# Last attention: one projection each for queries and keys, the sine products written across partition halves, and a moved schedule of the maxima's fold

**Profiler page.** One profiled execution on the slowest core, in us unless ns is written; L12 is line 12 of the kernel. 1 busy time (PEld: TensorE's weight loads), 2 busy tenths in 40 slices (PEclk: granted clock), 3 DMA queues, 4 the chain that ended last, 5 costly groups with the idle time before them and its releaser, 6 DMA issues.

```text
span 3018.1 us, 55793 instructions
## 1 busy us (share of the span) xinstructions
PE 2795.6 (93%) x20844; PEld 1517.9 (50%) x20844; DVE 2248.2 (74%) x4504; ACT 1799.1 (60%) x4753; POOL 1478.3 (49%) x1899
## 2 busy tenths in 40 slices
PE   5878999998997999998897999998999999999997
PEld 4745666665443666665443666665233333333332
DVE  6558988984668989985577666654888888888882
ACT  4326776765324767765334666653476767777776
POOL 4039989884228989896221111112244344344332
PEclk9889999999998999999998999999899999999999
DMA  6711111111000111111101111002434334344230
GB/s 156 171 63 26 26 38 26 32 32 26 22 4 16 28 36 26 38 26 33 31 1 42 42 42 43 29 18 77 136 85 115 102 100 117 86 112 114 76 87 16
DMA packets 165821, 173.55 MB, mean 58 GB/s; under 512 B 22123, under 2 KB 153365, under 8 KB 161045
## 3 DMA queue, kind: packets, MB, share of 16 engines
q1 hardware_dynamic: 156958, 162.66, 20.4%
q10 hardware_dynamic: 8592, 7.31, 0.8%
HBM read 85.27 MB, written 55.31 MB: 47 GB/s over the span
## 4 chain that ended last, share of the span: by engine, by line
PE 78%; DVE 8%; ACT 7%; issue 4%; POOL 3%; DMA 1%; ACTq 0%; POOLq 0%; SPq 0%; DVEq 0%
PE ps L1780 8%; PE ps L1770 8%; PE ps L104 7%; PE ps L1714 7%; PE ps L568 6%; PE ps L617 4%; PE ps L603 4%; PE ps L635 4%; PE ps L595 3%; PE ps L581 3%; PE ps L870 3%; PE ps L880 3%; PE ps L889 3%; PE ps L1113 2%; ACT l_pm L658 2%
## 5 line engine op out<-in xcount | busy, mean ns | idle before, releaser
L1963 DVE TENSOR_REDUCE h_mx<-ps 128x1 f32<-128x512 f32 x1024 | 647.9, 682 | 87.4 <-PE ps L1714 86.8
L1897 ACT ACTIVATE h_pt<-ps 128x512 f32<-128x512 f32 x1024 | 548.9, 601 | 203.1 <-PE ps L1770 201.5
L658 ACT ACTIVATE l_pm<-ps,l_nmx 128x128 f32<-128x128 f32 x1024 | 360.6, 378 | 204.8 <-DVE l_nmx L738 204.7
L1714 PE MATMUL ps<-h_ks,h_qs 75*128 75x512 bf16 x1024 | 396.1, 389 | 10.8 <-DVE h_mx L1963 5.1
L1770 PE MATMUL ps<-h_qs,h_ks 75*128 75x512 bf16 x1024 | 387.0, 383 | 2.9 <-ACT h_pt L1897 2.6
L543 POOL TENSOR_TENSOR l_t<-l_t 128x1024 f32<-128x1024 f32 x128 | 302.6, 2364 | 49.4 <-DVE l_t L729 49.3
L507 POOL TENSOR_TENSOR l_pm<-l_pm,l_rc 128x1024 f32<-128x1024 f32 x128 | 243.1, 1899 | 118.0 <-DVE l_rc L755 116.4
L568 PE MATMUL ps<-l_wq,R 128*128 128x512 f32 x512 | 248.9, 611 | 29.2 <-DVE l_t L729 29.1
L1780 PE MATMUL ps<-h_pt,h_va 128*32 128x512 f32 x2048 | 272.5, 604 | 0.0
L536 POOL TENSOR_TENSOR l_t<-l_t,l_inv 128x1024 f32<-128x1024 f32 x128 | 243.7, 1904 | 0.0
L1770 PEld LDWEIGHTS ps<-h_qs,h_ks 75*128 75x128 bf16 x1024 | 98.5, 97 | 283.4 <-ACT h_pt L1897 182.1
(11 more groups left out here) (215 smaller groups left out, 5776.7 us busy)
## 6 DMA issues: line engine op xcount, KB each, us to landing
qk_scratch<-h_part SPq DMA_DIRECT2D x96, 384.0 KB, 3.5
h_qs<-qk_scratch SPq DMA_DIRECT2D x16, 1152.0 KB
h_ks<-qk_scratch SPq DMA_DIRECT2D x16, 1152.0 KB
c_w<-in_taps SPq DMA_DIRECT2D x16, 1024.0 KB, 7.5
l_vs<-l_vt SPq DMA_DIRECT2D x32, 512.0 KB, 5.8
l_vs<-l_vt SPq DMA_DIRECT2D x32, 384.0 KB, 3.7
a_xin<-in_x SPq DMA_DIRECT2D x16, 256.0 KB, 5.7
s_scratch<-m_s ACTq DMA_DIRECT2D x16, 256.0 KB, 4.1
```

The costliest lines, as they stand in the source:

```text
L658: ins = a.e.activation(self.PM[:, k, w8, :], ps[:, 4 + half, 128 * (w8 % 4):128 * (w8 % 4) + 128], ACT.Exp, bias=self.nmx[:, k, w8:w8 + 1] ...
L1714: pe.e.matmul(self.k.ps[:, at % 3, :], self.QS[k][:, h, 128 * qt:128 * qt + 128], self.KS[k][:, h, :], start=True, stop=True).then_inc(sel ...
L1897: a.e.activation(self.PT[:, key % 2, j, n, :], ps[:, 3 + at % 3, :], ACT.Exp, scale=1.0 / math.sqrt(8.0)).then_inc(self.exp, 1)
L1963: v.e.tensor_reduce(self.mx[:, b % 2, u:u + 1], self.k.ps[:, at % 3, :], AX, ALU.max, negate=True).then_inc(self.maxed, 1)
```

**Timings so far.**

| | before |
|---|---|
| median of 3 runs | 3019.41 us |
| the profiled execution's own time | 3019.95 us |
| its span | 3018.1 us |
| TensorE matmul busy | 2795.6 us (93%) |
| VectorE busy | 2248.2 us (74%) |
| ScalarE busy | 1799.1 us (60%) |
| GpSimd busy | 1478.3 us (49%) |
| 2400 to 2600 us: TensorE, VectorE, ScalarE, GpSimd busy | 195.75, 168.62, 142.20, 78.74 us |
| 2400 to 2600 us: granted TensorE clock | 1.00 |
| projections of queries and keys (L1699), matmul instructions | 128 of 633 ns, two to a projection |
| their products with the tables (L1947) | 64 of 750 ns |

**Computes.**

```python
def apply_rope(x, rope):
    x1, x2 = (x[..., ::2], x[..., 1::2])
    cos = rope[..., ::2]
    sin = rope[..., 1::2]
    return jnp.concatenate([x1 * cos - x2 * sin, x1 * sin + x2 * cos], axis=-1)
B, N, _ = x.shape                      # 16, 512, 128
H, hd = (NUM_HEADS, HEAD_DIM)          # 16, 8
rope = build_rope_matrix(hd, N)

def proj(W, bias):
    y = x @ W.T + bias
    return y.reshape(B, N, H, hd).transpose(0, 2, 1, 3)
q = apply_rope(proj(Wq, bq), rope)
k = apply_rope(proj(Wk, bk), rope)
v = apply_rope(proj(Wv, bv), rope)
scores = jnp.einsum('bhqd,bhkd->bhqk', q, k) / math.sqrt(hd)
probs = jax.nn.softmax(scores, axis=-1)
out = jnp.einsum('bhqk,bhkd->bhqd', probs, v)
out = apply_rope(out, -rope)
out = out.transpose(0, 2, 1, 3).reshape(B, N, DIM)
return out @ Wo.T + bo
```

**Patch.** Queries and keys are projected once each. The columns of the projection are now the even channels in partitions 0 to 63 and the odd ones in 64 to 127. VectorE multiplies the whole tile by the cosines, and then each half of 64 partitions by the sines, written to the other half, so that GpSimd's sum stays as it was. The three products of one projection are placed in three slots (5, 6, 8 and 28, 29, 31), and TensorE's projections at 5 and 28 stay while those at 2 and 22 go. Some neighbours move by a few slots: the maxima's rows are sent out at 10 and 44 (9 and 41) and brought back at 22 and 53 (16 and 48), the bf16 parts are cast at 12 and 15, 34 and 38 (8 and 11, 31 and 34). The weights' tile is half as wide.

```diff
@@ -1582,7 +1582,7 @@
 
     def g_heads(self, g, b, s):
         if b < NB:
-            g.wait_ge(self.rotated, 4 * b + 2 * s + 2)
+            g.wait_ge(self.rotated, 2 * b + s + 1)
             g.e.tensor_tensor(self.rot[:, 0, :], self.rot[:, 0, :], self.rot[:, 1, :], ALU.add).then_inc(self.added, 1)
 
     def g_first(self, g, b, s):
@@ -1694,9 +1694,10 @@
             self.g_values(g, b + 1)
             gate(b)
 
-    def pe_heads(self, pe, b, s, n, bank):
+    def pe_heads(self, pe, b, s, bank):
+
         if b < NB:
-            pe.e.matmul(self.k.ps[:, bank, :], self.WA[:, 2 * s + n, :], self.XT2[:, b, :],
+            pe.e.matmul(self.k.ps[:, bank, :], self.WA[:, s, :], self.XT2[:, b, :],
                         start=True, stop=True).then_inc(self.hm, 1)
 
     def pe_values(self, pe, b, bank):
@@ -1716,14 +1717,14 @@
 
     def early_tensor(self, pe, experts):
         def guest(b, place):
-            if b == 14 and place < 4:
+            if b == 14 and place in (0, 2):
                 pe.wait_ge(self.w, 32 + 96)
                 pe.wait_ge(experts.xt, NB)
                 pe.wait_ge(experts.putx, NB)
-                pe.wait_ge(self.rotated, place)
-                self.pe_heads(pe, 0, place // 2, place % 2, 0)
+                pe.wait_ge(self.rotated, place // 2)
+                self.pe_heads(pe, 0, place // 2, 0)
             if (b, place) == (14, 5):
-                pe.wait_ge(self.rotated, 4)
+                pe.wait_ge(self.rotated, 2)
                 self.pe_values(pe, 0, 0)
             if b == 15 and place >= 4:
                 pe.wait_ge(self.vb_put, 1)
@@ -1742,10 +1743,10 @@
             pe.wait_ge(*six[0])
             six[0] = (sem, value)
 
-        def heads(b, s, n):
+        def heads(b, s):
             if b < NB:
-                bank_six(self.rotated, 4 * b + 2 * s + n + 1)
-                self.pe_heads(pe, b, s, n, 6)
+                bank_six(self.rotated, 2 * b + s + 1)
+                self.pe_heads(pe, b, s, 6)
 
         def values(b):
             if b < NB:
@@ -1803,13 +1804,9 @@
 
         for u in range(self.FIRST, 64):
             if u == 12:
-                heads(1, 0, 0)
-            if u == 16:
-                heads(1, 0, 1)
+                heads(1, 0)
             if u == 28:
-                heads(1, 1, 0)
-            if u == 32:
-                heads(1, 1, 1)
+                heads(1, 1)
             if u == 36:
                 fold(0, 0)
             maximum(0, u)
@@ -1817,27 +1814,23 @@
         for b in range(NB + 1):
             for slot in range(64 if b < NB else 24):
                 key, n, j = slot // 8, slot // 4 % 2, slot % 4
-                if slot == 2:
-                    heads(b + 2, 0, 0)
                 if slot == 3:
                     fold(b, 1)
                 if slot == 5:
-                    heads(b + 2, 0, 1)
-                if slot == 10 and b:
+                    heads(b + 2, 0)
+                if slot == 11 and b:
                     divide(b - 1, 3)
                 if slot == 21 and b:
                     flip_back(b - 1)
-                if slot == 22:
-                    heads(b + 2, 1, 0)
                 if slot == 23 and b:
                     project(b - 1)
                 if slot == 26:
                     divide(b, 0)
                 if slot == 28:
-                    heads(b + 2, 1, 1)
+                    heads(b + 2, 1)
                 if slot == 35:
                     fold(b + 1, 0)
-                if slot == 36:
+                if slot == 37:
                     values(b + 1)
                 if slot == 42:
                     divide(b, 1)
@@ -1911,25 +1904,25 @@
         for b in range(NB + 1):
             for slot in range(64 if b < NB else 24):
                 key, n, j = slot // 8, slot // 4 % 2, slot % 4
-                if slot == 9:
+                if slot == 10:
                     fold_out(b, 1)
-                if slot == 16:
+                if slot == 22:
                     fold_back(b, 1)
-                if slot == 41:
+                if slot == 44:
                     fold_out(b + 1, 0)
-                if slot == 48:
+                if slot == 53:
                     fold_back(b + 1, 0)
-                if slot == 8:
+                if slot == 12:
                     first_part(b + 2, 0)
-                if slot == 11:
+                if slot == 15:
                     other_parts(b + 2, 0)
                 if slot == 21 and b:
                     a.wait_ge(self.back, b)
                     a.wait_ge(self.oe_read, 5 * (b - 1) + 4)
                     a.e.copy(self.OE[:, :], ps[:, 6, :]).then_inc(self.oc, 1)
-                if slot == 31:
+                if slot == 34:
                     first_part(b + 2, 1)
-                if slot == 34:
+                if slot == 38:
                     other_parts(b + 2, 1)
                 if slot == 46:
                     a.wait_ge(self.fin_in[b % 2], 32 * (b // 2 + 1))
@@ -1941,11 +1934,19 @@
                     gathered((8 * b + key - 1) // 8, (8 * b + key - 1) % 8 // 2)
 
     def v_heads(self, v, b, s, n, bank):
+
         if b < NB:
-            v.wait_ge(self.hm, 4 * b + 2 * s + n + 1)
-            v.wait_ge(self.rested, 2 * b + s)
-            v.e.scalar_tensor_tensor(self.rot[:, n, :], self.k.ps[:, bank, :], self.cb[:, 2 * s + n:2 * s + n + 1],
-                                     self.RC[:, n, :], ALU.add, ALU.mult).then_inc(self.rotated, 1)
+            v.wait_ge(self.hm, 2 * b + s + 1)
+            if n == 0:
+                v.wait_ge(self.rested, 2 * b + s)
+                v.e.scalar_tensor_tensor(self.rot[:, 0, :], self.k.ps[:, bank, :], self.cb[:, s:s + 1],
+                                         self.RC[:, 0, :], ALU.add, ALU.mult)
+            else:
+                r, to = HALVES[n - 1][0], HALVES[2 - n][0]
+                ins = v.e.scalar_tensor_tensor(self.rot[to, 1, :], self.k.ps[r, bank, :], self.cb[r, s:s + 1],
+                                               self.RC[r, 1, :], ALU.add, ALU.mult)
+                if n == 2:
+                    ins.then_inc(self.rotated, 1)
 
     def v_values(self, v, b, bank):
         if b < NB:
@@ -1967,7 +1968,8 @@
         def guest(b, place):
             if b == 14 and place < 4:
                 v.wait_ge(self.w, 32 + 96)
-                self.v_heads(v, 0, place // 2, place % 2, 0)
+                for n in range(3) if place % 2 else ():
+                    self.v_heads(v, 0, place // 2, n, 0)
             if (b, place) == (14, 4):
                 self.v_values(v, 0, 0)
             if b == 15 and place >= 3:
@@ -2014,12 +2016,12 @@
         for u in range(self.FIRST, 64):
             if u == 12:
                 heads(1, 0, 0)
-            if u == 16:
-                heads(1, 0, 1)
+            if u in (14, 16):
+                heads(1, 0, 1 + u // 16)
             if u == 28:
                 heads(1, 1, 0)
-            if u == 32:
-                heads(1, 1, 1)
+            if u in (30, 32):
+                heads(1, 1, 1 + u // 32)
             if u == 36:
                 fold(0, 0)
             maximum(0, u)
@@ -2027,25 +2029,21 @@
         v.wait_ge(self.rest_in, 32 + 32)
         for b in range(NB + 1):
             for slot in range(64 if b < NB else 24):
-                if slot == 2:
-                    heads(b + 2, 0, 0)
                 if slot == 3:
                     fold(b, 1)
-                if slot == 5:
-                    heads(b + 2, 0, 1)
-                if slot == 10 and b:
+                if slot in (5, 6, 8):
+                    heads(b + 2, 0, (5, 6, 8).index(slot))
+                if slot == 11 and b:
                     divide(b - 1, 3)
-                if slot == 22:
-                    heads(b + 2, 1, 0)
                 if slot == 23 and b:
                     project(b - 1)
                 if slot == 26:
                     divide(b, 0)
-                if slot == 28:
-                    heads(b + 2, 1, 1)
+                if slot in (28, 29, 31):
+                    heads(b + 2, 1, (28, 29, 31).index(slot))
                 if slot == 35:
                     fold(b + 1, 0)
-                if slot == 36:
+                if slot == 37:
                     values(b + 1)
                 if slot == 42:
                     divide(b, 1)
@@ -2272,8 +2270,8 @@
         "rope_t": np.ascontiguousarray(np.stack([c4, s4], 1)),
         "ones": np.ones((3, 16 * 512), f).astype(b16),
         "none": np.zeros((3, 16 * 512), f).astype(b16),
-        "rope_c": np.ascontiguousarray(np.stack([np.repeat(np.concatenate([c4, s4], 1), 16, 1).T,
-                                                 np.repeat(np.concatenate([-s4, c4], 1), 16, 1).T])),
+        "rope_c": np.ascontiguousarray(np.stack([np.repeat(np.concatenate([c4, c4], 1), 16, 1).T,
+                                                 np.repeat(np.concatenate([s4, -s4], 1), 16, 1).T])),
     }
 
 
@@ -2288,7 +2286,7 @@
     at = np.arange(256)
```

(9 more changed lines are left out.)

**Outcome.** Change in run time: +0.29%.

The kernel takes 3024.94 us (median of 20 runs, 3020.38 to 3029.85) against 3016.98 us (median of 20 runs, 3010.11 to 3021.64) before: ratio 1.0029, interval 1.0021 to 1.0036. It is slower by 0.2 to 0.4%, some 8 us. The forecast was 2998 us. Runs of one kernel differ by up to 15 us, so single traces are compared here stretch by stretch, never by their ends.

A forecast was written before the change was run, and what follows sets the result against it. TensorE was taken to bound the last attention's stage, busy for 98% of it. Saving 1.72 us a batch, with waits cancelling within 0.4 us, gave 1.6 us over fourteen batches, 22 us: 2998 us, 2988 to 3008 in 8 of 10 cases.

The forecast's parts named there:

- 1.6 us saved in each of 14 batches: Steady stage of the last attention: 1.3 to 2.0 us saved a batch, 1.6 likely; 22 us over fourteen batches.
- what TensorE saves: Last attention: two of a batch's four projections go, 0.86 us each, 1.72 us of TensorE.
- half the partitions save VectorE nothing: Per half, three products of about 0.75 us instead of two, 64 partitions lasting as long as 128; 1.5 us more a batch.
- the wait for VectorE: Slots 28 to 31: VectorE needs 4.73 us against TensorE's 3.69, so TensorE waits 0.7 to 1.0 us for a maxima bank.
- a smaller measure: Behind slot 5: the same TensorE wait for a maxima bank as at slots 28 to 31, but smaller; no size given.
- I take old and new waits to cancel within 0.4 us: Each batch: new waits for VectorE offset by the vanished wait around slot 22, leaving 1.3 to 2.0 us saved.
- the output projection's wait at slots 22 and 23: Output projection waits for the product at slot 22, 0.9 us of idle weight load in 13 batches; this wait goes.
- the first two batches bring nothing: Before the steady stage, where VectorE sets the pace during first maxima: nothing gained, up to 1.5 us lost.
- late rows of the maxima: Rows land behind large query and key loads; TensorE stands 2 to 3 us twice a batch, about 3040 us; slower: 0.06.

**Why the prediction was wrong.**

**The main cause.** The prediction expected 1.6 us saved in each of 14 batches, 22 us in all; the kernel became 8 us slower (3024.94 against 3016.98 us). Each steady batch of the last attention lost two projections, 1.72 us of TensorE, and gained as much waiting, so it takes 55.16 us instead of 55.09. The two last full batches carry no projections, and the first of them takes 49.70 us before and 49.57 after. So projections cost a batch 5.39 us before (four of 0.86 us, 3.44 us, and 1.95 us of waits) and 5.59 us after (1.72 us and 3.87 us of waits). The runs split the 3.87 us: without the third product a batch took 53.62 us (1.54 us less); with the casts of the queries' parts three slots earlier on top, 52.07 us (again 1.55 us less, and the kernel at 2970.89 us, ratio 0.9859); 0.78 us is left.

**Right: what TensorE saves, and that half the partitions save VectorE nothing.** The prediction took 0.86 us for a projection and 0.75 us for a product over 64 partitions. A product over 64 x 512, read in one half of the partitions and written to the other, took 750 ns in the trace after, one over 128 x 512 751 ns. The Trainium skill, page "VectorE: DVE Perf Modes", section on the TRN2 errata, gives an instruction's cost as a fixed term and one for the elements per partition, with none for the number of partitions; the trace agrees, by these two durations.

**Right in kind, too small: the wait for VectorE.** The prediction saw 4.73 us of VectorE against 3.69 us of TensorE where three products stand, and a wait of 0.7 to 1.0 us. Measured, four slots behind the products: slots 32 to 35 grew from 2.94 to 4.19 us, 1.25 us, and slots 8 to 11 from 3.33 to 4.17 us, 0.84 us, which the prediction called a smaller measure. At slot 11 the division needs bank 6, which the third product was still reading. With the third product left out 0.90 and 0.66 us of these went.

**Wrong: the step "I take old and new waits to cancel within 0.4 us".** They grew by 1.92 us. Besides the size above, a wait was missed, on a path that the prediction left out, as if it cost nothing: VectorE's product, GpSimd's sum, ScalarE's cast, GpSimd again, the turn back. The prediction credited the change with the output projection's wait at slots 22 and 23, 0.9 us. That wait did go, but slots 20 to 23 fell only from 6.21 to 5.77 us, though a projection of 0.86 us left them too, because a new wait took its place: the turn back at slot 21 waits 1.31 us at the matmul for GpSimd (1.8 us of weight load). Before the change GpSimd was done at 2484.79 us, ahead of the turn back's matmul at 2485.96. In the kernel without this wait (third product gone and casts earlier) these slots took 4.24 us, so it costs 1.53 us. GpSimd works in order. It finishes the parts of the batch after the next before it turns the outputs of the last one, and for each part it needs a cast from ScalarE. Those casts moved from slots 8 and 11 to 12 and 15, in a line of the diff that the prediction gave no price. (An old wait that the prediction didn't count went too: slots 0 to 3 fell by 1.45 us, 0.59 more than the projection at slot 2.)

**How it hangs together.** In the trace of the kernel after the third product ends at 2481.56 us, GpSimd's sum at 2482.89, and the cast begins at 2483.08, right behind an exponential that stands ahead of it. From the cast to the turn back it is 8.20 us; it was 8.22 us without the third product and 8.21 with the sum cut to 0.32 us. So the cast's slot sets this wait, and slots 20 to 23 stayed at 5.79 and 5.78 us in those two kernels. With the third product gone and the casts earlier they were 4.24. Earlier casts with the third product in place were not run. The rows give an estimate: the sum that a cast needs ends only 0.19 us ahead of it, so that alone they could bring some 0.2 us. That the third product is what the late slots were made for is therefore likely, not shown; if so, its price is more than its 0.75 us on an engine with room.

**Missed: the clock.** The equal batches leave 7 of the 8 us. The prediction had no term for a change of the granted clock. Two traces of the kernel after show it at half in short dips in three and in four of thirteen batches, 1.6 us longer each, 4.8 and 6.4 us in sum; the traces of before and of before with only the maxima's way back moved show none there. The first batch took 61.5 and 56.5 us against 54.2, with a mean clock of 0.82 and 0.86 against 0.94; without the third product it was 0.93 and 52.7 us, but why the half clock lasts longer there isn't settled. Each of the seven dips begins 1.0 to 1.6 us behind the start of a matmul that had stood in one of the two new waits: five at the turn back, two at slots 32 to 35. The same waits stand in every batch, and what picks the three or four batches isn't known. Where one wait was taken away the dips behind it went: without the third product two dips, both at the turn back; with a useless projection put into the wait at the turn back one, at slots 32 to 35; with the third product gone and the casts earlier, none. These are single traces. The Trainium skill, page "TensorE: Matmul & The Clock Gate", section "A second HAM failure mode: psum-queue depth-cycling", tells of a kernel whose short idle spells between groups of matmuls, from cycling through its PSUM banks, made the clock go back and forth. The traces here agree in kind; their spells are 0.9 and 1.3 us of waiting for other engines, and the clock falls rarely. What isn't settled is the exact sum: the run with the filled wait came out at a ratio of 1.0026 against 1.0028 and 1.0029, within the intervals.

**Right: the first two batches bring nothing.** Up to 1.5 us of loss was forecast. To the first maximum the kernel gained 3.2 us (78.4 to 75.2), and gave back 3.3 us before the first score (48.6 to 51.9).

**The rival named in the prediction, late rows of the maxima, isn't the cause.** With only their slots moved in the kernel before, the ratio was 1.001 (1.0001 to 1.002), some 3 us, and its trace shows 2.4 us more over thirteen batches, 2.2 of it in slots 56 to 59 of five of them. In the kernel after these slots take 3.27 us, as before.

**What to carry to other kernels.**

Work taken from the busiest engine counts only if no other engine is asked for more in the same few microseconds: add up both engines over the four slots in question, and then follow what hangs on the last of the added instructions through every engine that works in order. A slot number moved "to make room" is a cost of its own; read for each moved instruction who waits for it next. Where two things arrive within 0.2 us of each other ahead of a wait, as the sum and the cast's slot here, taking away one alone may show nothing (the earlier sum gave nothing); the test is to take away both.

**What the runs showed of the hardware beyond that.**

Idle time of TensorE of under 2 us in a row was at times followed by half clock for a few microseconds: busy 2.68 of 4 us, and then a mean clock of 0.57 over the next 4 us. The same wait stood in every batch, and only three or four of thirteen had such a dip. A dip cost 1.6 us. The trade can be turned round: a projection of 0.86 us that nobody needs, put into such a wait, left a batch at 55.17 us, with fewer dips (one instead of three or four), though no gain that the timing could tell.
